# The third hot chunk's parts and slices ahead of the first turn, with one instruction per slice

### What does this kernel compute?

```python
e = jnp.stack([tbl_f[ids[:, f]] for f in range(40)], axis=1)   # (2048, 40, 32)
z = jnp.einsum('bke,kef,bkf->bk', e[:, I], W, e[:, J])         # 780 pairs I < J
h = jnp.concatenate([z, dense_ctx], axis=1)                    # (2048, 796)
h = jnp.maximum(h @ W_top1 + b_top1, 0.0)
h = jnp.maximum(h @ W_top2 + b_top2, 0.0)
y = h @ W_top3
```

### What was edited?

Before quad 0 now stand also six of the ten slices of the group's third hot chunk, and VectorE's two subtractions for it. The table rows are laid out so that slice kk holds rows 125 kk to 125 kk + 124 in every table; one instruction then serves all fields of a slice, where a chunk with tables of two sizes took two. Slices (1, 4), (2, 5), (3, 4), (3, 5) and (3, 8) (chunk, slice) of group 0 are built by ScalarE. The queue of SyncE waits for the first gathered rows before it fetches weight pieces 2 and 3. Some side steps of group 1 and the turn of chunk 9 move by a quad or two.

```diff
 def hot_fields(c, kk):
-    return [f for f in range(FPC) if kk < SLICES[FPC * c + f]]
-def hot_runs(c, kk):
...
+    fields = [f for f in range(FPC) if kk < SLICES[FPC * c + f]]
+    assert fields == list(range(fields[0], FPC))
+    return fields
...
+ACT_EARLY = [(1, 4), (2, 5)]
+ACT_THEN = [(3, 4), (3, 5), (3, 8)]
 ACT_FIRST, ACT_LAST = (4, 3), (8, 7)
 def on_act(h, kk):
-    return ACT_FIRST <= (h, kk) <= ACT_LAST and kk % 2 == 1
+    return (h, kk) in ACT_EARLY + ACT_THEN or ACT_FIRST <= (h, kk) <= ACT_LAST and kk % 2 == 1
...
 for _c in range(2):
     BEFORE += hot_chunk(0, _c)
+BEFORE += hot_chunk(0, 2)[:6]
 N_BEFORE = len(BEFORE)
 BEFORE += turn(0, 1)
-place(0, 0, hot_chunk(0, 2)[:2])
-place_pairs(0, 0, 2, hot_chunk(0, 2)[2:])
-place_pairs(0, 2, 2, hot_chunk(0, 3))
+place(0, 0, hot_chunk(0, 2)[6:8])
+place(0, 1, hot_chunk(0, 2)[8:])
+place_pairs(0, 1, 3, hot_chunk(0, 3))
...
-place_pairs(1, 6, 5, hot_chunk(2, 0))
+place_pairs(1, 6, 4, hot_chunk(2, 0))
+place_pairs(1, 10, 1, layer1_steps(0, 3))
 place_pairs(1, 11, 1, layer1_steps(0, 2))
-place_pairs(1, 12, 1, layer1_steps(0, 3))
-place_pairs(1, 13, 2, layer2_steps(0, 0))
-place_pairs(1, 15, 2, layer2_steps(0, 1))
-place_pairs(1, 17, 1, [("layer3", 0)])
-place_pairs(1, 18, 4, hot_chunk(2, 1))
-place_pairs(1, 22, 3, hot_chunk(2, 2))
+place_pairs(1, 12, 2, layer2_steps(0, 0))
+place_pairs(1, 14, 2, layer2_steps(0, 1))
+place_pairs(1, 16, 1, [("layer3", 0)])
+place_pairs(1, 17, 4, hot_chunk(2, 1))
+place_pairs(1, 21, 4, hot_chunk(2, 2))
...
-    for _c, _q in [(4, 4), (5, 9), (6, 15), (7, 21), (8, 29), (9, 37)]:
+    for _c, _q in [(4, 4), (5, 9), (6, 15), (7, 21), (8, 29), (9, 38)]:
...
             spread_ids(2)
+            spread_ids(3)
+
+            sp.wait_ge(s_rows[0], 16 * BLOCKS)
             w_piece(2)
-            spread_ids(3)
             w_piece(3)
...
             first_parts(1)
+            build(HOT_STEPS.index(("hot", *ACT_EARLY[0])))
             for step in BEFORE:
                 side(step)
                 if step[:2] == ("hot", 0) and is_last(step[1], step[2]):
                     first_parts(2)
+            build(HOT_STEPS.index(("hot", *ACT_EARLY[1])))
             for step in SIDE[0]:
                 side(step)
...
-                for f, fields, slices in hot_runs(HOT_LIST[h][1], kk):
-                    at = sum(k for k in SLICE_KINDS if k < slices) + kk
-                    dve.tensor_scalar(onehot[:HOT_P, n % OH_SLOTS, f:f + fields, :],
-                                      idh[:HOT_P, h % IDH_SLOTS, f:f + fields, :],
-                                      row_no[:HOT_P, at:at + 1], None, ALU.is_equal).then_inc(s_hot, 1)
+                f = hot_fields(HOT_LIST[h][1], kk)[0]
+                dve.tensor_scalar(onehot[:HOT_P, n % OH_SLOTS, f:, :], idh[:HOT_P, h % IDH_SLOTS, f:, :],
+                                  row_no[:HOT_P, kk:kk + 1], None, ALU.is_equal).then_inc(s_hot, 1)
...
-                build(n)
+                if n == 2 * OH_SLOTS + 4:
+                    last_parts(2)
+                if not on_act(*HOT_STEPS[n][1:]):
+                    build(n)
             turn_rows(0)
-            last_parts(2)
```

More of the change, by code:

```diff
@@ L39 @@
 assert all(TABLE_ROWS[f] % HOT_P == 0 and TABLE_ROWS[f] <= 2048 for f in HOT_FIELDS)
-SLICE_KINDS = sorted(set(SLICES))
+MAX_SLICES = max(SLICES)
 PARTS = 3
@@ L175, in slice_no @@
     return sum(hot_slices(c) for _, c in HOT_LIST[:h]) + kk
+ACT_EARLY = [(1, 4), (2, 5)]
+ACT_THEN = [(3, 4), (3, 5), (3, 8)]
 ACT_FIRST, ACT_LAST = (4, 3), (8, 7)
 def on_act(h, kk):
-    return ACT_FIRST <= (h, kk) <= ACT_LAST and kk % 2 == 1
+    return (h, kk) in ACT_EARLY + ACT_THEN or ACT_FIRST <= (h, kk) <= ACT_LAST and kk % 2 == 1
 def builds(n, act):
-    return sum(len(hot_runs(HOT_LIST[h][1], kk)) for _, h, kk in HOT_STEPS[:n] if on_act(h, kk) == act)
+    return sum(on_act(h, kk) == act for _, h, kk in HOT_STEPS[:n])
 def is_last(h, kk):
@@ L355 @@
     BUILD_QUADS[_n] = max(_ahead, HOT_QUADS[_n - OH_SLOTS] if _n >= OH_SLOTS else -1, min(HOT_QUADS[_n], 0))
-ACT_BUILDS = [max(HOT_QUADS[_n - OH_SLOTS] // 2 * 2 + 3, HOT_QUADS[_n] - 6) if on_act(_h, _kk) else None
-              for _n, (_, _h, _kk) in enumerate(HOT_STEPS)]
+ACT_BUILDS = [max(HOT_QUADS[_n - OH_SLOTS] // 2 * 2 + 3, HOT_QUADS[_n] - 6)
+              if on_act(_h, _kk) and (_h, _kk) not in ACT_EARLY else None for _n, (_, _h, _kk) in enumerate(HOT_STEPS)]
 assert all(_at is None or _at % 2 == 1 and _at < _use for _at, _use in zip(ACT_BUILDS, HOT_QUADS))
@@ L427, in dlrm_kernel @@
         tab = sb("tab", [P, PARTS, table_at(LATE_CHUNK, 0) * E], BF16)
-        row_no_i = sb("row_no_i", [P, sum(SLICE_KINDS)], I32)
-        row_no = sb("row_no", [P, sum(SLICE_KINDS)])
+        row_no_i = sb("row_no_i", [P, MAX_SLICES], I32)
+        row_no = sb("row_no", [P, MAX_SLICES])
         eye = sb("eye", [P, P])
@@ L633, in _ @@
                                pattern=[[-1, P]], channel_multiplier=1).then_inc(s_eye, 1)
[L634 to L638, removed]
+            pool.iota(row_no_i[:], pattern=[[HOT_P, MAX_SLICES]], base=0, channel_multiplier=1).then_inc(s_iota, 1)
             for k, (g, c) in enumerate(GATHER_LIST):
@@ L711, in _ @@
             act.copy(ids_half_sb[:], ids_hot_sb[:]).then_inc(s_half, 1)
[L712 to L719, removed]
             def build(n):
                 _, h, kk = HOT_STEPS[n]
-                act.wait_ge(s_idh[h % IDH_SLOTS], 16 * (h // IDH_SLOTS))
+                if h < IDH_SLOTS:
+                    act.wait_ge(s_first_idh, h + 1)
+                else:
+                    act.wait_ge(s_idh[h % IDH_SLOTS], 16 * (h // IDH_SLOTS))
                 _, h_before, kk_before = HOT_STEPS[n - OH_SLOTS]
@@ L729, in build @@
                     act.wait_ge(s_hot_used, slices_used(n - OH_SLOTS + 1))
-                for f, fields, slices in hot_runs(HOT_LIST[h][1], kk):
-                    at = sum(k for k in SLICE_KINDS if k < slices) + kk
[L732 to L740, removed]
+                f, made = hot_fields(HOT_LIST[h][1], kk)[0], builds(n, True)
+                act.wait_ge(s_row_no, 1)
+                if made > 0:
+                    act.wait_ge(s_hot_act, made)
+                act.activation(far[:HOT_P, f:, :], idh[:HOT_P, h % IDH_SLOTS, f:, :],
+                               ACT.Abs, bias=row_no[:HOT_P, kk:kk + 1], scale=-1.0).then_inc(s_near, 1)
+                act.wait_ge(s_near, made + 1)
+                act.activation(onehot[:HOT_P, n % OH_SLOTS, f:, :], far[:HOT_P, f:, :],
+                               ACT.Relu, bias=1.0, scale=-1.0).then_inc(s_hot_act, 1)
+            first_parts(1)
+            build(HOT_STEPS.index(("hot", *ACT_EARLY[0])))
+            for step in BEFORE:
+                side(step)
+                if step[:2] == ("hot", 0) and is_last(step[1], step[2]):
+                    first_parts(2)
+            build(HOT_STEPS.index(("hot", *ACT_EARLY[1])))
+            for step in SIDE[0]:
+                side(step)
             for n in range(1, ALL_QUADS, 2):
@@ L743, in _ @@
                     act.wait_ge(s_mlp_w, 6 * 16)
-                for m, (_, h, kk) in enumerate(HOT_STEPS):
-                    if on_act(h, kk) and ACT_BUILDS[m] == n:
+                if n == 3:
+                    first_parts(LATE_CHUNK)
+                for m in range(len(HOT_STEPS)):
+                    if ACT_BUILDS[m] == n:
                         build(m)
@@ L790, in _ @@
             places(0, 1)
-            dve.wait_ge(s_iota, len(SLICE_KINDS))
+            dve.wait_ge(s_iota, 1)
             dve.tensor_copy(row_no[:], row_no_i[:]).then_inc(s_row_no, 1)
@@ L1128 @@
             IDS_ROWS, IDS_COLS),
-        "hot_tables": np.pad(np.concatenate([x[f"tbl_{f}"].reshape(HOT_P, -1) for f in HOT_FIELDS], axis=1),
+        "hot_tables": np.pad(np.concatenate([x[f"tbl_{f}"].reshape(-1, HOT_P, E).swapaxes(0, 1).reshape(HOT_P, -1)
+                                              for f in HOT_FIELDS], axis=1),
                              ((0, P - HOT_P), (0, 0))),
```

### What did one profiled run look like?

One profiled execution on the slowest core, in us unless ns is written; L12 is line 12 of the kernel. 1 busy time (PEld: TensorE's weight loads), 2 busy tenths in 40 slices (PEclk: granted clock), 3 DMA queues, 4 the chain that ended last, 5 costly groups with the idle time before them and its releaser, 6 DMA issues. The chain is left out here.

```text
span 654.5 us, 12189 instructions
## 1 busy us (share of the span) xinstructions
PE 619.8 (95%) x5242; PEld 187.8 (29%) x5242; DVE 555.6 (85%) x555; ACT 133.8 (20%) x134; POOL 444.4 (68%) x456
## 2 busy tenths in 40 slices
PE   9569989999999999999999999999999999999998
PEld 5223322222222222222232232222222222222333
DVE  7599899998888998889988997789998878888751
ACT  5210667811012520262010000010010000100003
POOL 6787777777777777777777777777777777740000
PEclk9879999999999999999999999999999999999999
DMA  6512610120011010001021000000011000000000
GB/s 205 173 42 39 242 46 14 16 79 14 14 22 22 16 47 15 14 15 46 14 53 25 15 14 14 14 15 14 13 19 25 15 15 15 15 11 0 1 1 0
DMA packets 19589, 22.69 MB, mean 35 GB/s; under 512 B 8632, under 2 KB 16392, under 8 KB 19280
## 3 DMA queue, kind: packets, MB, share of 16 engines
q0 software_dynamic: 14336, 7.37, 7.5%
q1 hardware_dynamic: 5040, 14.27, 6.8%
q10 hardware_dynamic: 160, 0.28, 0.1%
HBM read 21.04 MB, written 0.06 MB: 32 GB/s over the span
## 5 line engine op out<-in xcount | busy, mean ns | idle before, releaser
L647 POOL DMA_INDIRECT rows<-tables,ids_sb x448 | 443.5, 990 | 137.8 <-issue 136.2
L857 DVE TENSOR_TENSOR prod<-u_ps,e_t 128x1024 f32<-128x1024 f32 x400 | 470.2, 1217 | 68.0 <-PE u_ps L990 43.1
L990 PE MATMUL u_ps<-e_t,w_sb 32*128 32x512 f32 x1440 | 206.2, 642 | 24.3 <-DVE prod L857 16.2
L1002 PE MATMUL z_ps<-prod,ones 128*32 128x512 f32 x1600 | 193.2, 598 | 0.0
L990 PEld LDWEIGHTS u_ps<-e_t,w_sb 32*128 32x128 f32 x1440 | 56.8, 183 | 157.3 <-DVE prod L857 122.9
L898 PE MATMUL shared_ps<-z_t,w_sb 128*128 128x512 f32 x190 | 93.9, 617 | 0.3 <-DVE h_sb L869 0.3
L1002 PEld LDWEIGHTS z_ps<-prod,ones 128*32 128x32 f32 x1600 | 41.9, 109 | 137.0 <-DVE prod L857 70.1
L925 PE MATMUL shared_ps<-onehot,tab 125*32 125x512 bf16 x1074 | 70.7, 392 | 4.2 <-DVE onehot L810 3.5
L810 DVE TENSOR_SCALAR onehot<-idh,row_no 125x2048 bf16<-125x2048 f16 (+2 forms) x104 | 61.9, 633 | 0.0
L697 ACT COPY z_t<-z_ps 128x512 f32<-128x512 f32 x28 | 16.4, 586 | 174.0 <-PE z_ps L1002 174.0
L898 PEld LDWEIGHTS shared_ps<-z_t,w_sb 128*128 128x128 f32 x190 | 32.4, 189 | 58.8 <-issue 53.8
(11 more groups left out here) (50 smaller groups left out, 104.5 us busy)
## 6 DMA issues: line engine op xcount, KB each, us to landing
rows<-tables,ids_sb POOLq DMA_INDIRECT x448
idh<-ids_half SPq DMA_DIRECT2D x10, 512.0 KB
w_sb<-w SPq DMA_DIRECT2D x1, 1792.0 KB
w_sb<-w_int SPq DMA_DIRECT2D x1, 1152.0 KB, 7.5
w_sb<-w_int SPq DMA_DIRECT2D x1, 896.0 KB, 7.2
z_t<-z_t SPq DMA_DIRECT2D x48, 16.0 KB
w_sb<-hot_tables SPq DMA_DIRECT2D x1, 640.0 KB, 6.9
w_sb<-w_int SPq DMA_DIRECT2D x1, 640.0 KB, 5.6
```

The source lines that it names most:

```text
L647: pool.indirect_dma_start(out=rows[:, slot, t, :], out_offset=None, in_=tables, in_offset=bass.IndirectOffsetOnAxis(ap=ids_sb[:, at:at + 1 ...
L857: dve.tensor_tensor(prod[:, n % PROD_SLOTS, 2 * half:2 * half + 2, :], u_ps[:, bank:bank + 2, :], e_i, ALU.mult).then_inc(s_prod, 1)
L990: mm = pe.matmul(u_ps[:, half_banks(n, r), :], w_sb[E * r:E * r + E, q * P:(q + 1) * P], e_t[E * r:E * r + E, e_slot(g, QUADS[q][0]), :], ...
L1002: mm = pe.matmul(z_ps[E * unit:E * unit + E, :], ones[:, E - FPC - FPC * pos:2 * E - FPC - FPC * pos], prod[:, n % PROD_SLOTS, unit, :], s ...
```

### How long did it take before?

| | before |
|---|---|
| median of 3 runs | 656.31 us (656.03 to 656.76) |
| profiled execution: time, span | 656.44 us, 654.5 us |
| PE busy | 619.8 us (95%) |
| DVE (VectorE) busy | 555.6 us (85%) |
| POOL (GpSimd) busy | 444.4 us (68%) |
| ACT (ScalarE) busy | 133.8 us (20%) |
| granted clock of the span | 0.99 |

### What did the forecast say?

The prediction took VectorE to set the pace for the first 65 us. It summed 7.7 - 1.3 = 6.4 us, taken as 6.5 us in all, giving 649.8 us, range 646.5 to 653.5.

### Did it help?

The kernel now needs 0.56% less time.

| | before | after |
|---|---|---|
| median | 656.76 us of 7 runs (656.03 to 659.26) | 653.55 us of 7 runs (650.46 to 654.84) |
| ratio to before, 95% interval | | 0.9944 (0.9923 to 0.9964) |
| profiled execution: time, span | 656.44, 654.5 us | 654.41, 652.6 us |
| DVE busy, instructions | 555.6 us, 555 | 549.7 us, 530 |
| ACT busy | 133.8 us | 151.4 us |

The account below looks back on a forecast made before the run.

Parts of the forecast that it names:

- The sum's main term: From the start to the ninth quad: 7.7 us less on VectorE minus a first product 1.3 us later, net 6.4 us.
- the idle time of VectorE and TensorE in front of the first turn: Before the first turn: VectorE idles 7.75 us, TensorE 6.01 us; third-chunk subtractions and six one-hot slices move into that time.
- the copy behind slice (1, 4): At the start: the slice sits before ScalarE's copy freeing the shared bank, so second-chunk matmuls start about 3 us later.
- the term that failed first: At the start: first quad at 32.3 us instead of 29.93, and the first product 1.3 us later than before.
- the second term: From first product to ninth quad: about 7.7 us less on VectorE, some 5.5 for the third chunk, three times about 0.7.
- a microsecond or more from single instructions: In groups 1 and 2: one instruction per slice saves another microsecond or so.
- the limit of the gathers: Last group, chunk 7: GpSimd issues gathers without pause, about 4.5 us spare, so a larger gain partly becomes a wait.
- The way to the slower side: At the start: ScalarE's two early slices chain with the shared bank, first quad near 38 us, about 658 us; slower 0.07.

### Why was the prediction right in kind and twice too large?

The main cause of the measured outcome: one 3.9 us build on ScalarE, slice 4 of the second chunk, stood in front of the 0.6 us copy that frees the one shared PSUM bank. It gave back 4.8 us by the medians (4.5 by the ratios) of the some 8 us that the rest of the change is worth. With that slice alone built by VectorE the kernel took 648.72 us (ratio to the kernel before 0.9875, 0.9843 to 0.9906); with it, as the change has it, 653.55 us (0.9944, 0.9923 to 0.9964); with the same slice still on ScalarE, but behind the copy, 649.86 us (0.9893, 0.9862 to 0.9924).

That the median still came within 0.05 us of the range is owed to the range's width and not to the sum. The sum's main term, 6.4 us for the start, shows as 0.6 us in the profiled execution at VectorE's second turn, the second transposition of gathered rows, between quads 10 and 11.

**Right: the idle time of VectorE and TensorE in front of the first turn can be filled.** Both waited there before, 7.75 and 6.01 us. With the two early slices on VectorE, the first product starts at 30.82 us with six more slices and two subtractions already done; before, it started at 32.20 us without them. That run took 648.41 us.

**Right: the copy behind slice (1, 4) delays the second chunk by 3 us.** The forecast comes to a start at about 21.55 us; the trace has 21.71 us, against 18.55 before.

**Wrong, the term that failed first: the first product 1.3 us later than before.** It came 4.1 us later, at 36.32 us. The forecast had the first quad at 32.3 us, which is near what comes out with the second chunk's 96 matmuls at their old 5.36 us (21.55 + 5.36, then 0.6 for the copy, 3.9 for the build of slice (2, 5) and 0.8 for its matmuls, 32.2 in all); behind the 3.94 us wait they took 8.01 us, with a granted clock of 0.50 from 22 to 26 us, half of 2.4 GHz. The copy, the build of slice (2, 5) and the first quad stand in a row behind them and moved with them. With extra transposes in that wait the matmuls took 5.36 us again and the kernel 652.21 us (0.9928, 0.9901 to 0.9954). The Trainium skill, page "TensorE: Matmul & The Clock Gate", section "What's actually happening", says that the array runs at 1.2 or 2.4 GHz by how busy it has been lately. The trace agrees, with 0.50 behind the wait and 1.00 where the wait was filled. The change hardly added slow time: the mean granted clock of the span is 0.990 before and 0.989 after. It moved the slow time to where it costs. Before, the clock was at 0.50 from 30 to 40 us, while VectorE was busy 9.97 of 10 us and set the pace; after, the slow matmuls stand where VectorE waits 4.54 us for TensorE.

**Wrong, the second term: 7.7 us less on VectorE's path up to the ninth quad** (its parts, 5.5 and three times 0.7, come to 7.6). From the first product to the ninth quad's product it was 37.7 us before (32.20 to 69.93) and 33.0 after (36.32 to 69.35): 4.7 us. The forecast took VectorE for the limit up to 65 us. Relieved, it was not: between 40 and 60 us it is busy 17.48 of 20 us (19.96 before), and waits for TensorE, whose clock falls twice more, behind a 3.2 us wait for a one-hot and behind a wait for a product (0.59 from 40 to 44 us, 0.66 from 50 to 55). The fourth chunk's first 48 matmuls take 4.46 us there. With transposes in all three waits they took 2.77 us, the stretch 31.4 us (33.84 to 65.22), so 6.3 of the 7.7 us were there, and the kernel took 649.92 us. That this is close to the forecast of 649.8 does not bear the sum out: it is another kernel, with 40 transposes more. The sum of both terms, 4.7 - 4.1 = 0.6 us, is what the second turn shows: it moved from 77.61 to 77.03 us.

**Right, but not bought by the move: a microsecond or more from single instructions.** Eight slices took VectorE 6.41 us as 16 instructions and 5.38 us as eight, 0.13 us less each. (The durations of single instructions, 623 + 365 against 749 ns, give more, but neighbours overlap: the 16 add up to 7.9 us and pass in 6.41.) One instruction per slice, alone on the kernel before, shortened VectorE's busy time from 555.6 to 552.8 us and gave 1.3 us (ratio 0.9973, 0.9957 to 0.9988). By the medians this part carries 1.3 of the 3.2 us. The Trainium skill, page "VectorE: DVE Perf Modes", section "The TRN2 errata — SBUF-src ops pay a fixed extra latency per instruction", says that splitting work pays a fixed cost once more; the trace agrees, with 0.13 us a slice.

**Not needed: the limit of the gathers.** It was put at 4.5 us of spare time for chunk 7 of the last group. GpSimd got through its issues 3.1 us earlier, which the forecast had allowed for as a way out, and even in the run that took 648.41 us no turn waits for a DMA.

**The way to the slower side** (both slices chain with the shared bank, first quad near 38 us) was the mechanism that acted: the first quad came at 35.01 us. It was told as a rival, with a time of some 658 us that did not come, and neither it nor the sum names the clock; the 2.8 us by which the first product (36.32 us) missed its forecast (33.5) would alone have brought the sum to 652.6 us.

What stays open: the runs separate the clock from the wait only in part. Filling the waits gains 3.6 us, taking slice (1, 4) out of the way 4.8 us, and the two overlap, since the second also removes the first fall of the clock. Filling the waits that are left with slice (1, 4) out of the way was not measured. Which part of the remaining move (weights behind the first rows, three later slices on ScalarE) is worth how much was not measured.

### What carries over to other kernels?

Before an idle engine is given work, look at what stands next in its own list: ScalarE was 20% busy, and 3.9 us in front of a 0.6 us copy cost 4.8 us, while the same work behind the copy cost some 1.1 us (649.86 against 648.72 us, which their intervals do not quite separate). When TensorE will wait for some microseconds (3.94 us here), price the work behind the wait at half clock too, above all where the next engine waits for it, or give it harmless matmuls: 40 small transposes in three waits gained 3.6 us here. After a relief of the limiting engine, take the next limit's rate from the relieved schedule, not from the old one. And when two profiles are compared, look at what ran ahead of the edit: 0.8 us of a 2.2 us difference was there already.

### What was not expected of the hardware?

The clock's falls differ between executions of one program. The seven of the changed kernel had mean granted clocks of 0.989 to 0.997 and took 650.46 to 654.84 us; the fastest was the one at 0.997. With TensorE's three waits filled by transposes all four executions had 1.000 and lay within 1.2 us (649.27 to 650.42). The Trainium skill, page "TensorE: Matmul & The Clock Gate", section "What's actually happening", calls the number of slow matmuls variable from run to run; these spreads agree.

Executions also differ ahead of what the edits touch, and there the granted clock does not tell. Four matmuls that spread the ids (8x512), from 7.64 us on, took 1.96 us in the profiled executions of the kernel before and of the changed one and 1.07 us in two others, all at a granted clock of 1.00. The first chunk's matmuls ended between 16.95 and 18.76 us in the eight profiled executions.

GpSimd's issues sped up where VectorE's short comparisons went. Before, one gather instruction lasted 4.71 us, during VectorE's row of 16 comparisons (timeline of the kernel before):

```profile
36.29 4.71 POOL L647 DMA_INDIRECT rows<-tables,ids_sb  x1 [0.30 <-issue]
```

In the changed kernel those near 40 us take 0.94 to 1.04 us. The kernel before with nothing but one instruction per slice points to the two-part comparisons: the four gathers that start during its eight whole-slice comparisons (34.13 to 39.51 us) take 1.02 to 1.37 us. They are not all of it, since single gathers last over 2 us elsewhere too (2.71 us at 43.82 us before, 2.21 us at 45.60 us in the changed kernel), and why instructions of 1536 and 512 elements hold a gather up more than those of 2048 is open.
